# Second cross attention with query and key weights folded into one matrix, and half of the shared expert's first layer moved into it

## The edit

The scores are `(xn Wq + bq)(ctx Wk + bk)^T`. The kernel after multiplies `Wq` by the transposed `Wk` once (`begin_pe`, `begin_act`), with bk as one more column, and then needs one product of each batch's normalized rows with the folded weights, and one product of that with the context itself. The key product and its two bias operations on ScalarE (ACT) are gone from each turn. The value product of the first batch goes ahead of its transposes. `dve_probs` goes ahead of the first layer norm's last step. The first layer of the shared expert for batches 0 to 3 is done in the last two turns of `cross1`; `route` keeps batches 4 and 5 ahead of the ranks and 6 and 7 behind them. The context of the next batches is loaded when the scores are made instead of when the values are.

```diff
@@ shared_h, shared_relu: out of route, so that cross1 calls them too (same matmuls, same Relu)
+def shared_h(pe, m, b, bank):
+    _, h_full, h_ready = m["shared"]
+    w = ffn1_buffers(m)
+    if b >= 2:
+        pe.wait_ge(h_ready, b - 1)
+    for i in range(KD):
+        for k in range(KD):
+            ins = pe.matmul(bank[:, i * S:(i + 1) * S], w["sw1"][:, k, i * P:(i + 1) * P],
+                            w["x3T"][:, k, b * S:(b + 1) * S], start=(k == 0), stop=(k == KD - 1))
+    ins.then_inc(h_full, 1)
+
+def shared_relu(act, m, b, bank):
+    shT, h_full, h_ready = m["shared"]
+    act.wait_ge(h_full, b + 1)
+    for i in range(KD):
+        ins = act.activation(shT[:, b, i, :], bank[:, i * S:(i + 1) * S], ACT.Relu, bias=ffn1_buffers(m)["sb1"][:, i:i + 1])
+    ins.then_inc(h_ready, 1)
@@ route, TensorE
-                for b in range(4):
-                    shared_h(pe, b)
+                for b in (4, 5):
+                    shared_h(pe, m, b, ps[2 + b % 2])
             pe_ranks(pe, r, m, nth, *last, ranks)
...
-                for b in range(4, B):
-                    shared_h(pe, b)
+                for b in (6, 7):
+                    shared_h(pe, m, b, ps[2 + b % 2])
@@ cross1, once at its start
+    def begin_pe(pe):
+        for d in range(KD):
+            for k in range(KD):
+                pe.transpose(s_ps[:, d * D + k * P:d * D + (k + 1) * P], wq[:, k, d * P:(d + 1) * P], ident[:, :])
+        for d in range(KD):
+            for k in range(KC):
+                ins = pe.transpose(pt_ps[:, d * S + k * CP:d * S + (k + 1) * CP], wk[:, k, d * P:(d + 1) * P],
+                                   ident[0:CP, 0:CP])
+        ins.then_inc(fold_pe, 1)
+        pe.wait_ge(fold_act, 1)
+        for k in range(KD):
+            for d in range(KD):
+                ins = pe.matmul(o_ps[0][:, k * CW:(k + 1) * CW], tile(wqT[:, d], k), wkT[:, d, :],
+                                start=(d == 0), stop=(d == KD - 1))
+        for c, (lo, hi) in enumerate(CHUNK):
+            for d in range(KD):
+                ins = pe.matmul(o_ps[1][0:hi - lo, 2 * c:2 * c + 2], wkT[:, d, lo:hi], bqk[:, :, d],
+                                start=(d == 0), stop=(d == KD - 1))
+        ins.then_inc(fold_pe, 1)
+        pe.wait_ge(fold_act, 2)
+
+    def begin_act(act):
+        act.wait_ge(fold_pe, 1)
+        act.copy(wqT.rearrange("p d k -> p (d k)"), s_ps[:, :])
+        keys = pt_ps[:, :].rearrange("p (d c) -> p d c", d=KD)
+        act.copy(wkT[:, :, 0:CP], keys[:, :, 0:CP])
+        act.copy(wkT[:, :, CP], bqk[:, 1, :])
+        act.copy(wkT[:, :, CP + 1:CW], keys[:, :, CP:KC * CP]).then_inc(fold_act, 1)
+        act.wait_ge(fold_pe, 2)
+        act.mul(fold.rearrange("p k c -> p (k c)"), o_ps[0][:, 0:KD * CW], D ** -0.5)
+        for c, (lo, hi) in enumerate(CHUNK):
+            ins = act.mul(bias[0:hi - lo, c, :], o_ps[1][0:hi - lo, 2 * c:2 * c + 2], D ** -0.5)
+        ins.then_inc(fold_act, 1)
@@ cross1, pe_turn
         if second:
-            product(pe, s_ps, S, lambda q, k: tile(qT[:, k], q), lambda q, k: kT[:, k, :], KD).then_inc(att_job, 1)
+            product(pe, s_ps, S, lambda q, k: tile(tT[0:CP + 1 - k, k], q), lambda q, k: ctxT[0:CP + 1 - k, par, k, :], KC)\
+                .then_inc(att_job, 1)
         if first:
-            product(pe, kq_ps, S, lambda i, k: tile(wk[:, k], i), lambda i, k: cx[0:CP, k, :], KC).then_inc(kvq_job, 1)
+            if f == 0:
+                values(pe, cx)
...
+        if b >= B - 1:
+            if b == B - 1:
+                pe.wait_ge(w_in, 48)
+                pe.wait_ge(kvq_act, 2 * B)
+            for i in range(2):
+                shared_h(pe, m, 2 * (b - B + 1) + i, (kq_ps, xy_ps)[i])
         if first:
-            product(pe, kq_ps, S, lambda i, k: tile(wq[:, k], i), lambda i, k: xnT[:, k, :], KD).then_inc(kvq_job, 1)
+            for c, (lo, hi) in enumerate(CHUNK):
+                for k in range(KD):
+                    ins = pe.matmul(kq_ps[0:hi - lo, c * S:(c + 1) * S], fold[:, k, lo:hi], xnT[:, k, :],
+                                    start=(k == 0), stop=(k == KD - 1))
+            ins.then_inc(kvq_job, 1)
             ge(pe, ffn_dve, b)
-            product(pe, vl_ps, D, ...)
+            if f > 0:
+                values(pe, cx)
@@ cross1, act_turn
-            for i in range(KD):
-                ins = act.activation(kT[:, i, :], kq_ps[:, i * S:(i + 1) * S], ACT.Identity, bias=bqk[:, 1, i:i + 1])
-            ins.then_inc(kvq_act, 1)
...
+        if b >= B - 1:
+            act.wait_ge(w_in, 48)
+            for i in range(2):
+                shared_relu(act, m, 2 * (b - B + 1) + i, (kq_ps, xy_ps)[i])
@@ cross1, dve_turn
             ln_variance(dve, ln[0], f)
+        if 0 <= b - 2 < EARLY:
+            dve_probs(dve, r, 2 * (b - 2), 2 * (b - 2) + 2)
+        if first:
             ln_apply(dve, ln[0], lambda q: tile1(x, f, q), lambda q: xn[:, q, :], f).then_inc(xn_ready, 1)
...
-                dve_probs(dve, r, 2 * (b - 2), 2 * (b - 2) + 2)
                 dve_best(dve, r, 2 * (b - 2), 2 * (b - 2) + 2)
@@ cross1, TensorE and ScalarE
             pe.wait_ge(m["c1_w_in"], 16 * 7)
-            pe.wait_ge(ones_set, 3)
+            pe.wait_ge(ones_set, 2)
+            begin_pe(pe)
             turns(pe, pe_turn)
...
-            act.mul(bqs, bqk[:, 0, :], D ** -0.5).then_inc(ones_set, 1)
+            begin_act(act)
```

More of the change, by code:

```diff
@@ L1252, in route @@
         sw1, sw2, sb1, x3T, cs = w["sw1"], w["sw2"], w["sb1"], w["x3T"], w["carve"]
[L1253 to L1256, removed]
-        ps, x = m["psum"], m["x"]
-    def shared_h(pe, b):
-        if b >= 2:
-            pe.wait_ge(h_ready, b - 1)
-        for i in range(KD):
[L1263 to L1266, removed]
+        shT, h_full, h_ready = m["shared"]
+        b2, cwT = cs.take(E1 + 1, D), cs.take(E1 + 1, NT, P)
+        assert cs.at <= m["shared_at"]
+        cw_full, cwT_ready, y_full, y_added, b2_in = (m["sem"]("s1_" + t) for t in (
+            "cw_full", "cwT_ready", "y_full", "y_added", "b2_in"))
+        ps, x = m["psum"], m["x"]
     with nc.Block(no_gpsimd_drain=True) as block:
@@ L1338, in _ @@
                 act_exp(act, r, nth, last[1] - last[0])
[L1339 to L1344, removed]
+                for b in range(4, B):
+                    shared_relu(act, m, b, ps[2 + b % 2])
                 for j in range(4):
@@ L1709, in cross1 @@
     sw1, sw2, sb1, x3T, cv = w["sw1"], w["sw2"], w["sb1"], w["x3T"], w["carve"]
+    at = cv.at
+    cv.at = m["shared_at"] = m["W1WORDS"] - 1400 - B * KD * S
+    m["shared"] = cv.take(P, B, KD, S), m["sem"]("s1_h_full"), m["sem"]("s1_h_ready")
+    cv.at, cv.words = at, m["shared_at"]
     got = Carve(m["r"], m["RW"]).take(P, NT, D)
     wq, wk, wv, rw, bqk, rb, ctxT = (v for v, _ in cross1_weights(m))
-    bqs, xn, xnT, n3 = cv.take(P, KD), cv.take(P, QT, D), cv.take(P, KD, S), cv.take(P, QT, D)
-    qT, kT, v = cv.take(P, KD, S), cv.take(P, KD, S), cv.take(P, QT, D + 1)
+    CW = KC * CP + 1
+    fold, bias = cv.take(P, KD, CW), cv.take(CP + 1, KC, 2)
+    xn, xnT, n3 = cv.take(P, QT, D), cv.take(P, KD, S), cv.take(P, QT, D)
+    tT, v = cv.take(CP + 1, KC, S), cv.take(P, QT, D + 1)
     p, pT, x3_now = cv.take(P, QT, S), cv.take(P, QT, S), cv.take(P, KD, S)
@@ L1724, in cross1 @@
     ctx_in = m["c1_ctx_in"]
+    fold_pe, fold_act = sem("c1_fold_pe"), sem("c1_fold_act")
     row_in, x2_ready = [sem(f"c1_row_in{i}") for i in range(4)], sem("c1_x2_ready")
@@ L1729, in cross1, with nth_job @@
     lg = m["logits"][:, 0:NT * E1]
+    wqT, wkT = pT.rearrange("p a b -> p (a b)").rearrange("p (d k) -> p d k", d=KD), \
+        p.rearrange("p a b -> p (a b)")[:, 0:KD * CW].rearrange("p (d c) -> p d c", d=KD)
+    CHUNK = ((0, CP + 1), (CP + 1, CW))
+    def begin_pe(pe):
[30 more added lines that the diff above has]
+        ins.then_inc(fold_act, 1)
+    def nth_job(f, name):
+        return 3 * f + (("V", "T", "Q") if f == 0 else ("T", "Q", "V")).index(name) + 1
     def transposes(pe, bank, src):
@@ L1745, in tile, with values @@
         return t[:, i * P:(i + 1) * P]
+    def values(pe, cx):
+        product(pe, vl_ps, D, lambda q, k: tile(cx[0:CP + 1 - k, k], q), lambda q, k: wv[0:CP + 1 - k, k, :], KC)\
+            .then_inc(kvq_job, 1)
     def pe_turn(pe, b, par, first, second, third):
@@ L1750, in pe_turn @@
         if second:
-            ge(pe, kvq_act, 3 * b + 3)
+            ge(pe, kvq_act, 2 * b + 2)
             ge(pe, att_act, 2 * b - 1)
-            product(pe, s_ps, S, lambda q, k: tile(qT[:, k], q), lambda q, k: kT[:, k, :], KD).then_inc(att_job, 1)
+            product(pe, s_ps, S, lambda q, k: tile(tT[0:CP + 1 - k, k], q), lambda q, k: ctxT[0:CP + 1 - k, par, k, :], KC)\
+                .then_inc(att_job, 1)
         if first:
-            ge(pe, ctx_in[1 - par], 16 * ((f - (1 - par)) // 2) + 16 if isinstance(f, int) else 8 * (f - (1 - par)) + 16)
-            ge(pe, kvq_act, 3 * f)
```

(44 more changed lines are left out.)

## What the kernel has to compute

```python
# second cross attention, one head: x (8, 256, 256), ctx_768 (8, 256, 192)
query = jnp.einsum('bqi,ih->bqh', image_features, Wq) + bq
key   = jnp.einsum('bkt,th->bkh', text_features, Wk) + bk
value = jnp.einsum('bkt,th->bkh', text_features, Wv) + bv
scores = jnp.einsum('bqh,bkh->bqk', query, key) * scale
weights = jax.nn.softmax(scores, axis=-1)
attended = jnp.einsum('bqk,bkh->bqh', weights, value)
...
# the mixture of experts behind it: 15 experts, 3 of them for each token, and a shared one
shared = jax.nn.relu(xt @ sW1 + sb1) @ sW2 + sb2
logits = xt @ router_W + router_b
top_p, top_i = jax.lax.top_k(probs, K)
...
x = x + _L1_xattn_ref(_layernorm(x), ctx_768, ...)
x = x + _L1_ffn_ref(_layernorm(x), ...)
```

## Baseline

| | |
|---|---|
| median of 3 runs | 1099.58 us (1098.41 to 1102.31) |
| profiled execution, its time | 1097.86 us |
| profiled execution, its span | 1096.1 us |
| mean granted clock of TensorE | 0.92 |
| PE busy | 938.4 us (86%) |
| DVE busy | 569.0 us (52%) |
| ACT busy | 447.9 us (41%) |
| POOL busy | 344.8 us (31%) |
| `cross1` | from about 754 to 873 us of the span |
| `route` | from about 873 to 920 us of the span |

### One profiled run, no edit

The page is one execution under the profiler, slowest core; times in us unless marked ns, Lnnn a source line. Parts: engine busy times, 40 slices in busy tenths (PEclk is TensorE's granted clock), DMA queues, the critical chain, the costliest instruction groups (busy, mean ns, idle before and its releaser), DMA issues. The chain is left out here.

```text
span 1096.1 us, 23438 instructions
## 1 busy us (share of the span) xinstructions
PE 938.4 (86%) x7994; PEld 796.3 (73%) x7995; DVE 569.0 (52%) x1668; ACT 447.9 (41%) x1008; POOL 344.8 (31%) x368
## 2 busy tenths in 40 slices
PE   7999999967889868888837999997999597999990
PEld 5677777756778768877737999995788474888870
DVE  2655556655778876888730000001578541555555
ACT  2545445532777756777602111111444130333320
POOL 3122111001344554455840111111126650344440
PEclk9999999989898888889758999997999798999995
DMA  7098999105243552345119654513343221344428
GB/s 231 9 329 291 415 424 424 84 5 124 89 123 88 136 141 60 87 136 140 52 36 329 210 177 168 185 58 111 124 160 136 88 87 39 118 124 132 125 96 311
DMA packets 80099, 169.93 MB, mean 155 GB/s; under 512 B 10385, under 2 KB 55714, under 8 KB 73858
## 3 DMA queue, kind: packets, MB, share of 16 engines
q1 hardware_dynamic: 63616, 91.05, 27.1%
q0 software_dynamic: 13632, 73.37, 17.4%
q10 hardware_dynamic: 2754, 4.22, 1.1%
HBM read 83.72 MB, written 84.89 MB: 154 GB/s over the span
## 5 line engine op out<-in xcount | busy, mean ns | idle before, releaser
L1533 POOL DMA_INDIRECT ys<-r_all,to x85 | 81.5, 959 | 268.9 <-DVE r_all L1496 160.3
L1455 PE MATMUL bank<-w_all,r_all 128*128 x616 | 146.9, 380 | 0.0
L913 ACT ACTIVATE r_all<-bank,r_all 128x256 f32<-128x256 f32 x256 | 108.9, 482 | 63.9 <-DVE r_all L964 62.5
L1455 PEld LDWEIGHTS bank<-w_all,r_all 128*128 128x128 f32 x616 | 110.6, 190 | 12.1 <-issue 0.4
L804 PE MATMUL bank<-ident,r_all 128*128 128x128 f32 x512 | 90.5, 305 | 4.3 <-issue 4.3
L1496 DVE COPY r_all<-bank 128x256 f32<-128x256 f32 x23 | 9.8, 425 | 162.1 <-PE bank L1455 162.1
L964 DVE TENSOR_REDUCE r_all<-bank 128x2 f32<-128x512 f32 x128 | 86.1, 680 | 10.7 <-PE bank L794 10.2
L1421 PE MATMUL bank<-r_all,w_all 128*128 128x128 f32 x736 | 87.4, 278 | 4.8 <-DMA w_all<-in_w 4.8
L1421 PEld LDWEIGHTS bank<-r_all,w_all 128*128 128x128 f32 x736 | 85.4, 194 | 5.2 <-issue 5.1
L970 POOL TENSOR_TENSOR r_all<-r_all 128x512 f16<-128x512 f32 x64 | 75.7, 1184 | 40.9 <-ACT r_all L920 40.8
L920 ACT COPY r_all<-bank 128x512 f32<-128x512 f32 x128 | 76.0, 594 | 23.0 <-PE bank L804 22.6
(11 more groups left out here) (198 smaller groups left out, 1780.1 us busy)
## 6 DMA issues: line engine op xcount, KB each, us to landing
zs<-z_all POOLq DMA_DIRECT2D x15, 2304.0 KB, 21.7
w_all<-in_w SPq DMA_DIRECT2D x31, 1024.0 KB, 5.0
zs<-z_all POOLq DMA_DIRECT2D x8, 2112.0 KB, 17.3
r_all<-zs SPq DMA_DIRECT2D x62, 144.0 KB, 2.1
w_all<-in_ew SPq DMA_DIRECT2D x12, 640.0 KB, 5.2
w_all<-k_parts SPq DMA_DIRECT2D x16, 384.0 KB, 4.7
q_parts<-w_all SPq DMA_DIRECT2D x24, 128.0 KB, 2.4
k_parts<-w_all SPq DMA_DIRECT2D x8, 384.0 KB, 2.6
```

The source lines that it names most:

```text
L913: ins = act.activation(p[:, h % 2, q, :], s_ps[h % 2][:, q * S:(q + 1) * S], ACT.Exp, bias=nmax[:, h % 2, q:q + 1])
L1455: ins = pe.matmul(y_ps[p][:, 0:D], hT[:, p, i, :], w2[:, bass.ds(e * (MK * D) + i * D, D)], start=(i == 0), stop=(i == MK - 1))
L1533: pool.indirect_dma_start(ys, bass.IndirectOffsetOnAxis(m["to"][:, j:j + 1], 0), y[:, u, :], None).then_inc(y_out[u], 16)
```

## Forecast, written ahead of the run

The prediction took TensorE to set the pace in the second cross attention's turns, with VectorE almost as full in late ones. Turns -7, start +5, end and routing -4.5 gave -6.5 us: 1093 us, range 1086 to 1099.

## Measured

Run time stayed within half a per cent, up by 0.38%.

The change makes the kernel slower: 1103.89 us median (1103.17 to 1107.87, 6 runs) against 1100.62 us (1098.41 to 1102.31, 6 runs: the three of the table before and three more), a ratio of 1.0038 with a 95% interval of 1.0020 to 1.0057. It is a small loss, but clear of the spread. The range of the prediction ended at 1099.

The account below looks back on a forecast made before the run.

Parts of the forecast that it names:

- The turns, forecast -7 us: Second cross attention's turns: two or three early turns 1.5 us shorter each, four late ones 0.8 us, about 7 us won.
- about 1.5 us of it is won where nothing else binds: Per turn of the second cross attention: removing the 1.89 us key product from TensorE wins about 1.5 us.
- VectorE's waits of 0.15 and 0.92 us: Late turns: VectorE almost full, waiting 0.15 us for scores, 0.92 us for GpSimd; so only about 0.8 us won each.
- The start, forecast +5 us: Start of second cross attention: transposes, copies, folded product, biases and scaling in series before the first query product, 5 us lost.
- the 16 transpose records forecast at 4.4 us: Start of second cross attention: 16 transpose records at 0.28 us each on the slow clock, 4.4 us.
- The end, forecast -4.5 us: Block end and routing: moved shared expert products cost about 3.5 us, routing gives back about 8 us; 4.5 us net won.
- push out the end of the cross-attention block by 3.5 us: Block end: two of four moved products fit TensorE's idle 5.48 us; the other two delay the end about 3.5 us.
- the routing block was to save 8 us: Routing block, bound by TensorE: loses 32 of 64 records, but its ranks then wait for VectorE; about 8 us less.
- The way to a slower kernel that the prediction named: Turns bound by VectorE win 2 us, start costs 8 us, late ranks leave 2 us back: 1103.5 us; slower's chance 0.07.

## Review

### Why the prediction was wrong

The prediction was 1093 us, 6.5 us less than before: -7 us in the turns of the second cross attention, +5 us at its start, -4.5 us at its end and in the routing. Measured was 1103.89 us, 3.3 us over the kernel before. **The main cause: without the key product TensorE idles twice in every turn, its clock drops to half, and the product that follows takes up to 3.5 us instead of 1.9.** That makes seven turns 11.8 us longer, 10.0 us of it in these seven products. The shared expert's move gives 11 us back at the end, so the total moves little. With the removed key product put back as a filler whose output nobody reads, and all else of the change kept, the kernel took 1094.58 us, about 9 us less, and the turns took 85.5 us against 95.65. That is as fast as the kernel before with the shared expert's move alone (1093.96 us), so with the filler the fold loses next to nothing, and wins nothing either.

**The turns, forecast -7 us, measured +11.8 us. This is the step that failed**, in two parts.

First, "about 1.5 us of it is won where nothing else binds", of the 1.89 us that the key product takes. The prediction counted TensorE's work from the scores on and took only the softmax as what the key product had hidden, at about 0.4 us; TensorE's wait for the exponentials alone is 1.22 us. And the key product hid a second chain: in program order VectorE starts on the next batch's residual sum and layer norm only behind the row maxima of the scores, with a step on GpSimd inside it, and in a late turn the normalized rows are ready about 6.2 us after the scores begin, whatever TensorE does (6.33 us before, 6.19 us after). TensorE needs those rows before it goes on to the attention output, query, value and next score products, one behind the other. So the loop was this chain and those products, 12 us. Before, TensorE's own work with its 0.53 us of idle time happened to be just as long (it started on the rows 0.05 us after they were ready), and the key product sat beside the chain: 1.89 us out, idle time from 0.53 to 1.22 + 0.94 = 2.16 us. At the full clock removing it is worth next to nothing: two turns with only half of it, in which the clock stayed up, lasted 11.93 us each, against 11.86 to 12.18 us before. VectorE's waits of 0.15 and 0.92 us did point this way, but were read as VectorE's total load and not as the chain from scores to normalized rows.

Second, the clock. No term of the prediction let it fall inside the turns; it stood at 1.00 there. It fell to 0.53 to 0.60 in seven of the eight attention output products, which took 3.15 to 3.52 us. Three runs tell what does it. With half of the key product in front of the exponentials one idle time shrank to 0.35 us and the other stayed at 0.84 to 1.33 us: clock down in seven, 1104.42 us. With the half in front of the normalized rows that idle time was closed from the second turn on and 1.22 us stayed: down in six of eight, 1102.08 us. With the whole product the idle times were 0.24 and 0.24 to 0.74 us from the second turn on: clock up in six of eight, 1094.58 us. It is TensorE's idle time, then, and not the shape of the new products, which all three contain.

**The start, forecast +5 us.** +0.4 us in the profiled pair, but +2.5 us in the five other profiles with the fold (16.4 us against 13.86). The difference between the two is mostly the first value product, 2.00 us in the one and 3.78 us in the others. The step's mechanism was right and its size too large: the 16 transpose records forecast at 4.4 us were 8 and took 1.9 us, and the first query product, which before ran at the slow clock in 3.78 us, took 1.97 us in all six profiles with the fold. With 2.5 us, +11.8 and -11.05 the sum is +3.3 us, the difference of the medians; that it comes out to the tenth is luck, as each term is from one or a few executions.

**The end, forecast -4.5 us, measured -11.05 us.** Two terms were mis-sized. The moved products were to push out the end of the cross-attention block by 3.5 us; it comes 1.5 us sooner after the last scores (19.69 against 21.18 us), because they fill idle times of 5.48 and 4.41 us, the second of which is a wait for the other engines and not TensorE's work. And the routing block was to save 8 us and saved 9.6: 10.07 us of products ahead of the ranks became 3.69, 7.15 became 3.70, and the ranks did not wait for VectorE. Moved by itself, without the fold, this part gave 1093.96 us (ratio 0.9934); the fold by itself gave 1113.46 us (1.0122). The two single effects, -6.7 and +12.8 us, add up to +6.1 us, more than the +3.3 us measured together. Each of these three numbers is uncertain by about 2 us, so this gap is hardly clear of noise. In the profile of the move alone TensorE was on the slow clock at the end (5.39 us for a piece that else takes 3.70) and the end gave 8.7 us of its 11, which would account for most of it; that this holds for the other executions is not shown.

The way to a slower kernel that the prediction named, 1103.5 us by a late start and late ranks, lands near the measured time but is not what happened: the start cost 0.4 to 2.5 us and not 8, the ranks did not wait, and the turns were what grew. Putting the three small routing operations on VectorE back in their old place changed nothing (1103.74 us).

What is not settled is how much idle time, and where, brings the clock down: the same 1.22 us did so in some turns and not in others, and in the first turn 1.96 us did so with the move alone (3.08 us for the attention output product) and not in the profile of the kernel before (1.90 us).

### What to carry to other kernels

Before taking work off the busiest engine, follow the loop and not the load: mark where that engine waits, or would wait, for a chain that starts at its own output, and count the removed work as won only if it lies outside that chain's shadow. On TensorE, work in the shadow can be worth more than nothing, since idle time in its place can halve the clock of what follows (shown here by the whole key product put back as a filler: 9 us less); a change that opens holes needs a term for that, with the matmul's duration at both clocks. And look at each part of a combined change alone: here the small one was worth 6.7 us and the large one cost 12.8.

### What the runs showed of the hardware

Idle times of 0.8 to 2 us stood ahead of each drop of TensorE's clock in the turns. In a late turn of 13.6 us, with idle times of 1.22 and 0.94 us, the granted clock was 0.53 during the product behind them and 1.00 right after; in a turn with 0.24 and 0.74 us left it stayed at 1.00. The Trainium skill, TensorE: Matmul & The Clock Gate, section "A second HAM failure mode: psum-queue depth-cycling", tells of a kernel whose short idle times between groups of matmuls make the clock swing between its two levels (HAM is its name for what sets that clock). The traces here agree: 0.53 in one product and 1.00 in the next.

The same instructions can meet either clock from one execution to the next. The first value product, behind the same start with the folded weights, took 2.00 us in one profile and 3.78 us in five others. With 1.22 us of idle time in each turn and the other idle time filled, two of eight turns kept the clock.

Unneeded matmuls made the kernel faster: 8 more records in each of seven turns, and 9 us less in all (1094.58 against 1103.89 us).
